# Clearing a weight matrix in one block ahead and seven blocks between Pool's products

### What does this kernel compute?

```
W = jnp.zeros((OUTDIM, INDIM)).at[row, col].add(nnz_weight)   # row, col = src, dst of edge_index
return x @ W.T + bias                                          # x is layernorm(x)
```

### Which lines change?

The single clearing of `mix` becomes a clearing of block 0 at the same place, and seven clearings of one block each, which Pool issues after its products 1 to 7 of the first sort. The wait ahead of the additions now counts all eight. The wait of the sync engine ahead of the `token_rows` stores stays at the first.

```diff
-            nc.gpsimd.memset(mix[:], 0.0).then_inc(cleared, 1)
+            nc.gpsimd.memset(mix[:, 0, :], 0.0).then_inc(cleared, 1)
             nc.gpsimd.memset(c.edges[:], 0.0).then_inc(emptied, 1)
...
             pool.wait_ge(keys_ready, 1)
             for i in range(CHUNK_BLOCKS):
                 give_keys(0, i)
-            pool.wait_ge(cleared, 1)
+                if 1 <= i < KT:
+                    nc.gpsimd.memset(mix[:, i, :], 0.0).then_inc(cleared, 1)
+            pool.wait_ge(cleared, KT)
             pool.wait_ge(tokens_filled, 16 * XS)
```

### What does the profiler show before the change?

One profiled execution on the slowest core, in us unless ns is written; L12 is line 12 of the kernel. 1 busy time (PEld: TensorE's weight loads), 2 busy tenths in 40 slices (PEclk: granted clock), 3 DMA queues, 4 the chain that ended last, 5 costly groups with the idle time before them and its releaser, 6 DMA issues. The chain is left out here.

```text
span 1822.9 us, 25309 instructions
## 1 busy us (share of the span) xinstructions
PE 1493.4 (82%) x6811; PEld 918.9 (50%) x6861; DVE 1129.6 (62%) x2293; ACT 613.1 (34%) x1855; POOL 839.7 (46%) x1041
## 2 busy tenths in 40 slices
PE   2577766699992999999994757998999999679998
PEld 1566644344462444444443644666666666345554
DVE  8896334389961111112114857899888989379895
ACT  1367665301110000000001214666666667311110
POOL 2267667621103777672002337777777776000000
PEclk9888888899995999999997988999999999689999
DMA  8000000132215866666203212212222133200001
GB/s 322 1 1 1 1 1 1 40 116 58 67 28 184 297 220 222 213 209 218 102 23 118 72 45 61 58 58 57 54 57 58 58 53 40 110 9 12 35 23 44
DMA packets 61126, 152.41 MB, mean 84 GB/s; under 512 B 15737, under 2 KB 26992, under 8 KB 60918
## 3 DMA queue, kind: packets, MB, share of 16 engines
q1 hardware_dynamic: 28950, 91.81, 14.0%
q0 software_dynamic: 17664, 37.51, 8.9%
q10 hardware_dynamic: 14432, 22.16, 3.7%
HBM read 116.83 MB, written 34.43 MB: 83 GB/s over the span
## 5 line engine op out<-in xcount | busy, mean ns | idle before, releaser
L1124 PE MATMUL hidden_ps<-ixing_and_expert_weights,token_turned 128*128 x544 | 238.4, 596 | 0.4 <-issue 0.3
L1453 POOL DMA_INDIRECT left_of_edge<-left_rows,gather_index x200 | 192.3, 962 | 86.6 <-issue 47.2
L1082 POOL DMA_INDIRECT edge_rows<-edge_row,address x160 | 188.5, 1178 | 80.7 <-issue 67.9
L431 POOL TENSOR_TENSOR mix<-mix,ixing_and_expert_weights 128x256 f32 x224 | 162.4, 725 | 78.3 <-POOL mix L431 50.9
L692 PE MATMUL slot_product<-ixing_and_expert_weights 128*128 128x256 f32 x448 | 137.7, 455 | 73.6 <-ACT ixing_and_expert_weights L619 70.7
L1556 ACT ACTIVATE edge_value<-left_of_edge,edge_value 128x64 f32<-128x64 f32 x800 | 195.8, 336 | 0.1
L1198 DVE TENSOR_TENSOR expert_hidden<-hidden_ps,expert_bias 128x512 f32<-128x512 f32 x17 | 11.8, 691 | 260.1 <-PE hidden_ps L1124 260.1
L1124 PEld LDWEIGHTS hidden_ps<-ixing_and_expert_weights,token_turned 128*128 128x128 f32 x544 | 102.8, 192 | 124.2 <-issue 124.2
L692 PEld LDWEIGHTS slot_product<-ixing_and_expert_weights 128*128 128x128 f32 x448 | 95.2, 225 | 110.5 <-ACT ixing_and_expert_weights L611 57.8
L879 PE MATMUL node_product<-mix,ixing_and_expert_weights 128*128 128x512 f32 x320 | 143.8, 605 | 6.0 <-PEq L99 6.0
L1488 DVE TENSOR_REDUCE slot_best<-score_spread_ps 128x4 f32<-128x512 f32 x200 | 136.6, 684 | 4.7 <-PE score_spread_ps L1613 4.6
(11 more groups left out here) (320 smaller groups left out, 2701.8 us busy)
## 6 DMA issues: line engine op xcount, KB each, us to landing
ixing_and_expert_weights<-in_L_ffn_w SPq DMA_DIRECT2D x8, 4096.0 KB, 16.8
expert_weight<-in_L_ffn_w SPq DMA_DIRECT2D x8, 2048.0 KB, 9.9
token_rows<-mix SPq DMA_DIRECT2D x17, 512.0 KB, 14.0
slot_token<-token_rows ACTq DMA_DIRECT2D x17, 512.0 KB, 3.7
expert_rows<-expert_result ACTq DMA_DIRECT2D x17, 512.0 KB, 6.1
expert_bias<-in_L_ffn_b SPq DMA_DIRECT2D x16, 512.0 KB, 16.3
x_nodes<-in_x SPq DMA_DIRECT2D x9, 512.0 KB
out<-x_nodes SPq DMA_DIRECT2D x9, 512.0 KB
```

Source lines behind the costliest of these rows:

```text
L431: nc.gpsimd.tensor_tensor(mine, mine, sums[:, g // 2 % 2, g % 2:g % 2 + 1, :], ALU.add).then_inc(added, 1)
L1082: pool.indirect_dma_start(out=edge_rows, out_offset=bass.IndirectOffsetOnAxis(ap=raw.address[:, j:j + 1], axis=0), in_=raw.row[:, j, :], i ...
L1124: ins = pe.matmul(hidden_ps[:, j, cols], token_turned[:, j, k, :], weight1[:, buffer, k, cols], start=(k == 0), stop=(k == KT - 1))
L1453: pool.indirect_dma_start(out=left[:, j, k, :], out_offset=None, in_=left_rows, in_offset=bass.IndirectOffsetOnAxis(ap=index[:, j, k:k + 1 ...
```

### What were the times without the change?

| | |
|---|---|
| time, median of 3 runs | 1823.4 us (1822.96 to 1824.21) |
| the profiled execution | 1824.89 us, span 1822.9 us |
| busy share of the span | PE 82%, DVE 62%, POOL 46%, ACT 34% |
| the clearing of `mix` on Pool | 6.92 us, from 1.27 us |
| Pool's products for the first sort | 10, of 1.68 us each, from 35.84 us |

### What happened to the run time?

Run time stayed within half a per cent, down by 0.3%.

The changed kernel takes 1816.81 us (median of 7 runs, 1815.35 to 1819.98), the kernel before 1823.14 us in the same comparison (median of 7, 1819.63 to 1825.16). The ratio is 0.997 with a 95% interval of 0.9959 to 0.9982, which is 5.5 us saved out of 1823.14, and 3.3 to 7.5 us by the interval (1823.14 x 0.0018 and x 0.0041); the two medians lie 6.3 us apart. The profiled execution took 1819.79 us with a span of 1817.7 us, 5.2 us less than the span of 1822.9 us before. Both profiled executions are slower than the median of their kernel.

What follows compares the result with a forecast made beforehand. VectorE alone was taken to set the pace where the change acts, shut out while Pool clears. Of at most 6.0 us, 4.7 were kept: 1823.4 - 4.7 = 1818.7 us, range 1817.3 to 1821.5.

Steps and rivals of the forecast that it cites:

- The main cause: Ahead of the first sort: VectorE is shut out while Pool clears; line 465 could start at 3.5 us instead of 9.52.
- The term of the edge arrays: At line 465: the edge work also needs three edge arrays, estimated at 4.8 us, so 4.7 of 6.0 us are kept.
- The seven moved clearings: Between Pool's products in the first sort: seven clearings of 0.87 us, 6.1 us in all, should hide in gaps of 1.34 us.
- The way to no gain: Beside the one-hots: VectorE shut out again, six each ending 0.75 us later, 4.5 us go back, time 1823.2 us.

### Why was the prediction right?

**The main cause**, as forecast: ahead of the first sort, VectorE was shut out while Pool cleared the weight matrix. A comparison of 128x128 took 6.98 us and ended 0.09 us behind the last of Pool's back-to-back clearings; with one block left ahead it takes 1.01 us, and the edge work starts at 5.22 us instead of 9.52. The forecast said that this work then runs without a gap up to the first one-hots. It has one wait of 0.49 us for TensorE, in both kernels, and moves as a whole: Pool's first product starts 4.29 us earlier (31.55 instead of 35.84 us).

Four runs bear on the cause. With the split alone, all eight clearings ahead, the comparison took 7.26 us and the time was 0.9999 (0.9986 to 1.0011) of before. With seven blocks in one piece right behind VectorE's constants, the next operation with one source took 4.48 us instead of 0.24, and the time was 1.0008 (0.9998 to 1.0017) of before, although block 0 was cleared, and the stores from it begun, about as early as in the changed kernel. With VectorE's three constants, that comparison among them, computed from two inputs beside the full clearing, they took 0.28 to 0.42 us each, which rules out that VectorE waited for something Pool had yet to deliver. With the seven blocks in one piece behind the first sort, where VectorE runs operations with two inputs, the time was 0.9972 (0.9963 to 0.9982) of before: the gain is there as soon as the clearing has left the head.

The Trainium skill, page SBUF — State Buffer, section "SBUF: two separate sides", describes this: VectorE and GpSimd share one pair of ports, "an exclusive lock, not a bandwidth split", which an operation of VectorE needs in its two-port mode, and with two inputs in SBUF only against a GpSimd operation that reads SBUF. The traces agree: a clearing reads nothing, and it held up the operations with one source (4.48 us instead of 0.24) and not those with two (0.29 us); beside the end of a Pool product, which reads SBUF, an operation with two inputs took 3.39 us instead of 2.83. No row names the mode in which an operation ran.

**The term of the edge arrays.** The forecast was that at most 6.0 us could be saved, and that the edge arrays would be seen at 4.8 us, which keeps 4.7. They were seen at 5.22 us, which keeps 4.30. The estimate was 0.4 us off. The profile of before showed only traffic that reached the size of the arrays at about 3.6 us, and the 1.2 us that the estimate put on top came from no row; in the other runs that have this wait it ended between 4.91 and 5.25 us.

**The seven moved clearings** were expected to hide in gaps of 1.34 us at 0.87 us each. They take 0.95 us and hide: 0.45 us of such a gap are left. With the seven moved behind the sort in one piece, it is 21.82 us from the start of Pool's third product to that of its tenth, against 21.79 us with the clearings between them. So the place between the products is not needed; behind the sort did as well.

**The way to no gain**, that the shutting out would return beside the one-hots, did not come about: a one-hot that runs beside a clearing takes 1.09 us, as without one. It has two inputs, one of them in PSUM. The price of 0.75 us that the forecast gave to each such meeting stood in no row; by the rows of before the clearing would have ended 0.70 us behind the start of the one-hot (47.82 - 1.34 + 0.87 - 46.65).

**The sum.** The forecast was 4.7 us saved, 1818.7 us, in a range of 1817.3 to 1821.5 us. Measured are 5.5 us by the ratio, with an interval of 3.3 to 7.5, and 6.3 us between the medians. The median of 1816.81 us lies 0.5 us below the lower end of the range; taken from the 1823.4 us that the forecast started from, the ratio gives 1817.9 us, inside it. That the kernel is faster is shown; that it is so by over 0.2%, to which the forecast gave 0.66, is likely and not certain, as the lower end of the interval is 0.18%. The mechanism accounts for 4.30 us, which is 0.4 less than forecast and which the interval allows. What lies between 4.3 and 5.5 us was not isolated, and if it is real, it made up for the 0.4 us by luck. The two traces show 4.77 us at the end of the first stage and 5.2 us over the span, but at the first of these points single executions of kernels without any gain are already up to 2.4 us apart.

### What carries over to other kernels?

- A small VectorE operation that takes many times what its twin of the same size takes, and ends just behind a Pool operation (here 0.08 to 0.10 us), is probably waiting for Pool, although the profile counts it as busy: 6.98 us for a comparison whose twin took 0.27. Look for it by comparing equal forms on neighbouring lines.
- Put long Pool clearings where VectorE runs operations with two inputs or waits, as between the products of the sort and behind it; splitting the clearing without moving it changed nothing here, since VectorE got in between none of the pieces.
- When the delay at a kernel's head is removed, a transfer that was hidden behind it comes up; the gain is up to that transfer's arrival, here 4.3 of 6.0 us.

### What did the runs show of the hardware that was not expected?

Eight clearings of one block and the edge clearing behind them kept VectorE out for 7.26 us in one go, with each Pool operation starting about 0.05 us before the one ahead of it ended (one block took 0.94 us and the next clearing began 0.89 us after it). Had VectorE, waiting from 2.00 us, been let in at the end of the first clearing, it would have gone on at about 2.2 us (1.27 + 0.94). But where Pool waited for a signal between two clearings, VectorE did get in: with constants from two inputs beside the full clearing, its next operation with one source ended at 8.99 us, between Pool's second clearing, which ended at 8.89 us, and the end of its third at 9.41 us. The operation behind it was then held by that third clearing: it took 0.58 us instead of 0.24 and ended at 9.50 us.

The start of TensorE's first sort varied between kernels in which TensorE does the same work there: from Pool's second product to its third it was 5.45 us with the clearing right behind the constants, 5.68 us with constants from two inputs, 5.91 us with all eight clearings ahead, 6.52 us in the changed kernel, 6.73 us before and 7.08 us with the clearing behind the sort. The first matmuls in it mostly take 577 to 581 ns, the longest 714 ns, and the later ones 352 ns, and the moment at which they become faster differs. The granted clock reads 1.00, its upper level of 2.4 GHz, through the whole sort in all six, so the record of the clock does not explain it and the cause stays open. This alone puts these profiled executions up to 1.6 us apart (7.08 - 5.45).
